# Banded attention scores taken for a pair of heads on 64 queries, masks taken by block, one exponential over two banks

**Trace summary.** How to read it: one execution, slowest core, us unless ns; L and a number is a source line. 1 busy time by engine, 2 the same in 40 slices (tenths; PEclk the granted TensorE clock), 3 DMA queues, 4 the chain that set the end, 5 groups by cost and what they waited for, 6 DMA issues and landing times.

```text
span 2491.3 us, 52836 instructions
## 1 busy us (share of the span) xinstructions
PE 2356.3 (95%) x15748; PEld 1881.1 (76%) x15749; DVE 1701.4 (68%) x4644; ACT 1105.3 (44%) x2072; POOL 1319.0 (53%) x1589
## 2 busy tenths in 40 slices
PE   6799999999999999999999999999999999997998
PEld 5577777777777777777777777777777777766776
DVE  5577777667766777777667766777777667753664
ACT  1244444444444444444444444444444444434654
POOL 2255555555555555555555555555555555552776
PEclk8699999999999999999999999999999999998999
DMA  6134444444444435445434434444444434442553
GB/s 159 17 81 104 103 102 103 96 93 87 89 88 89 88 89 103 103 102 103 96 92 88 88 89 88 89 89 103 103 102 103 96 92 87 88 84 98 187 187 103
DMA packets 149708, 245.99 MB, mean 99 GB/s; under 512 B 35234, under 2 KB 90914, under 8 KB 149666
## 3 DMA queue, kind: packets, MB, share of 16 engines
q1 hardware_dynamic: 136996, 211.93, 40.4%
q0 software_dynamic: 12672, 33.58, 3.7%
HBM read 58.72 MB, written 52.43 MB: 45 GB/s over the span
## 4 chain that ended last, share of the span: by engine, by line
PE 72%; DVE 14%; issue 9%; POOL 2%; SPq 1%; ACT 1%; DMA 1%; DVEq 0%; POOLq 0%; ACTq 0%
PE ffn_bank L1458 15%; PE ffn_bank L1309 14%; PE score_bank L1475 10%; PE mix_bank L1493 9%; PE score_bank L1407 6%; DVE row_max L1064 5%; PE mix_bank L1309 4%; DVE score_bank L1058 4%; PE score_bank L1309 4%; PE score_bank L1338 2%; DVE stats L841 2%; POOL out_rows L664 1%; PE ffn_bank L1646 1%; PE mix_bank L1416 1%; PE mix_bank L1365 1%
## 5 line engine op out<-in xcount | busy, mean ns | idle before, releaser
L727 ACT ACTIVATE probs<-score_bank 128x512 f32<-128x512 f32 (+1 forms) x1024 | 468.6, 549 | 242.5 <-PE score_bank L1475 239.5
L608 POOL TENSOR_SCALAR_AFFINE_SELECT probs<-probs 128x768 f32<-128x768 f32 x512 | 480.9, 968 | 137.5 <-ACT probs L727 137.1
L1458 PE MATMUL ffn_bank<-w,hidden 128*128 128x256 f32 x2048 | 482.8, 379 | 0.0
L1058 DVE COPY_PREDICATED score_bank<-wraps,score_bank 128x254 f32<-128x254 uint32 x1024 | 384.5, 421 | 114.4 <-PE score_bank L1407 104.2
L1458 PEld LDWEIGHTS ffn_bank<-w,hidden 128*128 128x128 f32 x2048 | 370.3, 190 | 42.9
L1064 DVE TENSOR_REDUCE row_max<-score_bank 128x2 f32<-128x258 f32 x1024 | 386.9, 421 | 0.0
L1407 PE MATMUL score_bank<-k_stack,q_pad 96*128 96x256 f32 (+1 forms) x2048 | 349.3, 297 | 35.8 <-DVE row_max L1064 26.5
L1407 PEld LDWEIGHTS score_bank<-k_stack,q_pad 96*128 96x128 f32 x2048 | 296.1, 193 | 99.7 <-DVE row_max L1064 58.8
L713 ACT ACTIVATE hidden<-ffn_bank,b_col 128x512 f32<-128x512 f32 x256 | 176.5, 690 | 371.4 <-PE ffn_bank L1309 327.9
L1475 PE MATMUL score_bank<-q_pad,k_stack 98*128 98x512 f32 (+1 forms) x1024 | 316.7, 414 | 1.3 <-DVE row_max L1064 0.8
L527 POOL TENSOR_TENSOR per_tile<-per_tile,minus_half 128x4 f32<-128x4 f32 x32 | 33.3, 1041 | 494.8 <-DVE per_tile L1045 494.8
(11 more groups left out here) (197 smaller groups left out, 3990.5 us busy)
## 6 DMA issues: line engine op xcount, KB each, us to landing
q_pad<-q_h SPq DMA_DIRECT2D x512, 128.0 KB, 2.4
k_stack<-k_h SPq DMA_DIRECT2D x512, 64.0 KB, 2.1
q_pad<-q_l SPq DMA_DIRECT2D x256, 128.0 KB, 2.4
attended<-shape_constants SPq DMA_DIRECT2D x32, 544.0 KB, 10.4
x_in<-in_L_attn_x SPq DMA_DIRECT2D x32, 512.0 KB
k_stack<-k_l SPq DMA_DIRECT2D x256, 64.0 KB, 2.0
hidden<-attended SPq DMA_DIRECT2D x18, 512.0 KB, 4.0
ctxT<-attended SPq DMA_DIRECT2D x8, 512.0 KB, 4.2
```

Of the source, the lines that this page charges most:

```text
L608: done = nc.gpsimd.affine_select(out=part, in_=part, compare_op=ALU.is_ge, fill=0.0, base=0 if sign == 1 else WINDOW - P, pattern=[[0, n], ...
L727: nc.scalar.activation(probs[:, p % 4, 4 * P * kc:4 * P * kc + n], score_bank[kc][:, 0:n], ACT.Exp, scale=SCALE).then_inc(exp_done, 1)
L1058: nc.vector.copy_predicated(keys[:, :, 0:P - 1], wraps[:, 0:P - 1].unsqueeze(1).broadcast_to([P, 2, P - 1]), keys[:, :, P + 1:2 * P]).then ...
L1458: last = mm(bank[:, D * (t % 2):D * (t % 2) + D], hidden[:, m, P * t:P * t + P], w2[:, m, :], start=m == 0, stop=m == NM - 1)
```

**Starting point.**

- time, median of 3 runs: 2490.78 us (2489.34 to 2493.04)
- the profiled execution: its own time: 2493.07 us
- its span: 2491.3 us
- mean granted TensorE clock: 0.98
- TensorE busy (PE): 2356.3 us, 95%
- VectorE busy (DVE): 1701.4 us, 68%
- GpSimd busy (POOL): 1319.0 us, 53%
- ScalarE busy (ACT): 1105.3 us, 44%
- one pass of the loop, by the chain: 68.0 us (from 1004.56 to 1072.54)

**Reference program.**

```python
h = layer_norm(x, ln1_w, ln1_b)
q, k, v = (h @ Wq + bq), (h @ Wk + bk), (h @ Wv + bv)        # each split in 16 heads of 16
band = (j > i) | (i - j > 128)
scores = einsum('blhd,bmhd->bhlm', q, k) * scale + where(band, NEG_INF, 0)
ctx = einsum('bhlm,bmhd->blhd', softmax(scores), v)
x = x + ctx @ Wo + bo
x = x + gelu(layer_norm(x, ln2_w, ln2_b) @ W1 + b1) @ W2 + b2
...
x = x + block(_layernorm(x))
x = x + expert_of_position(_layernorm(x)) 
```

**Change tried.** Four things change together. The queries of a pair of heads are laid out by 64: 64 queries of one head beside the same 64 of the other (`q_h`, `q_l`, `q_pad`). A first-score product then has 128 columns of weights (64 queries of both heads) by up to 192 keys instead of 128 queries of one head by up to 256; there are still four a head, and the predicated copy folds 64 keys into place instead of 127. The row maxima come out with the two heads on the partitions, so one transposition takes the place of four, and ScalarE copies 64 rows of 128 instead of 16 of 512. The exponential runs over two adjoining banks (1024 and then 768 columns) instead of four times over one. GpSimd masks each block of 128 keys by itself, two `affine_select` of 256 elements a block, six a pair instead of two of 768, starting as soon as the block's exponential is done, and the context product waits by block. In the loop the second half of the q projection goes ahead of the values, the first scores and a part of `down` ahead of the output projection, and VectorE's `outputs(d, 1)` ahead of head 3's maximum.

```diff
--- before.py
+++ after.py
...
+    parts["wraps_half"] = (np.arange(HALF)[None, :] <= r[:, None] % HALF).astype(np.float32)
...
-        score_bank = [ctx.enter_context(nc.psum_tensor(f"score_bank{i}", [P, 512], F32)) for i in range(4)]
+        score_banks = ctx.enter_context(nc.psum_tensor("score_banks", [P, 4 * 512], F32))
+        score_bank = [score_banks[:, 512 * i:512 * i + 512] for i in range(4)]
...
-        q_h = sb("q_h", [P, KD, 2, L], F32R)
-        q_l = sb("q_l", [P, KD, 2, L], F32R)
+        q_h = sb("q_h", [P, KD, NTH, 2, HALF], F32R)
+        q_l = sb("q_l", [P, KD, NTH, 2, HALF], F32R)
-        q_pad = sb("q_pad", [P, NPAIR, 2, L], F32R)
+        q_pad = sb("q_pad", [P, NPAIR, 2 * L], F32R)
-        maxT = ctxT[0:16, 0:2, :]
+        maxT = ctxT[:, 0, 0:P]
-        row_max = sb("row_max", [P, NT, NH])
-        max_parts = sb("max_parts", [P, NT, 2, 2, NH // 2], F32R)
-        inv_sum = sb("inv_sum", [P, NT, NH])
+        row_max = sb("row_max", [P, NPAIR, NTH])
+        max_parts = sb("max_parts", [P, 2, 2, NPAIR // 2 * NTH], F32R)
+        inv_sum = row_max[:, :, :].rearrange("p a b -> p (a b)").rearrange("p (t h) -> p t h", t=NT)
...
             def masks(b):
                 for p in range(NPAIR):
-
-                    until(pool, exp_done, b, NT * (p + 1))
-                    apart(pool, "Pool")
-                    blocks = probs[:, p % 4, 0:12 * P].rearrange("p (a h q) -> p a h q", h=2, q=P)
-                    same, after = blocks[:, :, 0, :], blocks[:, :, 1, :]
-
-                    for part, n, sign in ((same, 6, 1), (after, 6, -1)):
-                        done = nc.gpsimd.affine_select(
-                            out=part, in_=part, compare_op=ALU.is_ge, fill=0.0,
-                            base=0 if sign == 1 else WINDOW - P, pattern=[[0, n], [sign, P]],
-                            channel_multiplier=-sign)
-                    done.then_inc(probs_ready, 1)
+                    for kc in range(NT - 1):
+
+                        until(pool, exp_done, b, NT * p + kc + 1)
+                        apart(pool, "Pool")
+                        block = probs[:, p % 4, 4 * P * kc:4 * P * (kc + 1)].rearrange(
+                            "p (s i h r) -> p s i h r", s=2, h=2, r=HALF)
+                        for s, sign in ((0, 1), (1, -1)):
+                            done = nc.gpsimd.affine_select(
+                                out=block[:, s], in_=block[:, s], compare_op=ALU.is_ge, fill=0.0,
+                                base=0 if sign == 1 else WINDOW - P,
+                                pattern=[[sign * HALF, 2], [0, 2], [sign, HALF]], channel_multiplier=-sign)
+                        done.then_inc(probs_ready, 1)
             pool.wait_ge(pool_step, 6)
             norm1(0)
...
             def max_out(b, half):
-                nc.scalar.activation(maxT[:, half, :], mix_bank[half][0:16, :], ACT.Copy).then_inc(maxT_done, 1)
+                rows = slice(64 * half, 64 * half + 64)
+                nc.scalar.activation(maxT[rows, :], mix_bank[half][rows, 0:P], ACT.Copy).then_inc(maxT_done, 1)
             def exps(b, p):
-                for kc in range(NT):
-                    until(act, sT_ready, b, NT * p + kc + 1)
-                    if kc % 2 == 0 and p >= 4 and p % 2 == 0:
-
-                        until(act, ctx_half, b, p - 4 + kc // 2 + 1)
-                    n = 4 * P if kc < NT - 1 else 2 * P
-                    nc.scalar.activation(probs[:, p % 4, 4 * P * kc:4 * P * kc + n], score_bank[kc][:, 0:n],
-                                         ACT.Exp, scale=SCALE).then_inc(exp_done, 1)
+                for half in range(2):
+                    until(act, sT_ready, b, NT * p + 2 * half + 2)
+                    if p >= 4 and p % 2 == 0:
+
+                        until(act, ctx_half, b, p - 4 + half + 1)
+                    n = 8 * P if half == 0 else 6 * P
+                    nc.scalar.activation(probs[:, p % 4, 8 * P * half:8 * P * half + n],
+                                         score_banks[:, 1024 * half:1024 * half + n],
+                                         ACT.Exp, scale=SCALE).then_inc(exp_done, 2)
             def weights_out():
...
                 if b is not None:
                     values(b, 0)
+                    q_hi(b, 1)
                     values(b, 1)
+                    k_hi(b, 1)
                 if c is not None:
                     round_banks(c, cT_ready, mix_bank, cn_h, cTh_done)
-                if b is not None:
-                    q_hi(b, 1)
-                    k_hi(b, 1)
                 if c is None:
                     act.wait_ge(loaded, 16 * NLOAD)
                     nc.scalar.activation(route[0:DPOS, 8:16], route[0:DPOS, 0:NE], ACT.Sign).then_inc(sign_done, 1)
...
                 until(dve, exp_done, b, NT * (p + 1))
                 apart(dve, "DVE")
-                last = probs[:, p % 4, 12 * P:14 * P].rearrange("p (a q) -> p a q", q=P)
-                nc.vector.copy_predicated(last, wraps[:, :].unsqueeze(1).broadcast_to([P, 2, P]),
-                                          zeros[:, :].unsqueeze(1).broadcast_to([P, 2, P])).then_inc(last_ready, 1)
+                last = probs[:, p % 4, 12 * P:14 * P].rearrange("p (i h r) -> p i h r", h=2, r=HALF)
+                for h in range(2):
+                    done = nc.vector.copy_predicated(last[:, :, h, :], wraps[:, :].rearrange("p (i r) -> p i r", r=HALF),
+                                                     zeros[:, :].rearrange("p (i r) -> p i r", r=HALF))
...
                 nc.vector.tensor_scalar(var2[:, :], mv2[:, :, 1], EPS, None, ALU.add).then_inc(mv2_ready, 1)
             def head_max(b, h):
+
                 until(dve, s_ready, b, h + 1)
                 apart(dve, "DVE")
-                if h in NO_KEYS:
-
-                    nc.vector.memset(score_bank[2 * (h % 2)][:, 0:P], MASKED).then_inc(no_keys, 1)
-                    until(dve, no_keys, b, NO_KEYS.index(h) + 1)
+                p, s = h // 2, h % 2
+                if h == 0:
+
+                    nc.vector.memset(score_bank[0][:, 0:P], MASKED).then_inc(no_keys, 1)
+                    nc.vector.memset(score_bank[0][:, 2 * P:2 * P + HALF], MASKED).then_inc(no_keys, 1)
+                    until(dve, no_keys, b, 2)
                     apart(dve, "DVE")
                 for u in range(2):
-                    keys = score_bank[2 * (h % 2) + u][:, :].rearrange("p (t k) -> p t k", t=2)
-
-                    nc.vector.copy_predicated(keys[:, :, 0:P - 1],
-                                              wraps[:, 0:P - 1].unsqueeze(1).broadcast_to([P, 2, P - 1]),
-                                              keys[:, :, P + 1:2 * P]).then_inc(merged, 1)
+                    keys = score_bank[2 * s + u][:, :].rearrange("p (t k) -> p t k", t=2)
+
+                    nc.vector.copy_predicated(keys[:, :, 0:HALF],
+                                              wraps_half[:, :].unsqueeze(1).broadcast_to([P, 2, HALF]),
+                                              keys[:, :, P:P + HALF]).then_inc(merged, 1)
                 for u in range(2):
-                    keys = score_bank[2 * (h % 2) + u][:, :].rearrange("p (t k) -> p t k", t=2)
+                    keys = score_bank[2 * s + u][:, :].rearrange("p (t k) -> p t k", t=2)
                     until(dve, merged, b, 2 * h + u + 1)
-                    last = nc.vector.tensor_reduce(row_max[:, 2 * u:2 * u + 2, h], keys[:, :, 0:P + 1], AX_X, ALU.max)
+                    i = 4 * s + 2 * u
+                    last = nc.vector.tensor_reduce(row_max[:, p, i:i + 2], keys[:, :, 0:P], AX_X, ALU.max)
                 last.then_inc(max_done, 1)
             def max_split(b, half):
                 until(dve, max_done, b, 8 * half + 8)
-                src = row_max[:, :, 8 * half:8 * half + 8]
-                nc.vector.tensor_copy(max_parts[:, :, half, 0, :], src).then_inc(maxhi_step, 1)
+                src = row_max[:, 4 * half:4 * half + 4, :].rearrange("p a b -> p (a b)")
+                nc.vector.tensor_copy(max_parts[:, half, 0, :], src).then_inc(maxhi_step, 1)
                 until(dve, maxhi_step, b, half + 1)
-                nc.vector.tensor_tensor(max_parts[:, :, half, 1, :], src, max_parts[:, :, half, 0, :].bitcast(F32),
+                nc.vector.tensor_tensor(max_parts[:, half, 1, :], src, max_parts[:, half, 0, :].bitcast(F32),
                                         ALU.subtract).then_inc(parts_done, 1)
             def outputs(c, u):
...
                     output_bias()
                 if c is not None:
                     normalise(c)
-                if c is not None:
-                    rest_of_banks(c, mix_bank, cn_h, cTh_done, cn_l, cTl_done)
                 if b is not None:
                     q_lo(b, 1)
                     k_lo(b, 1)
+                if c is not None:
+                    rest_of_banks(c, mix_bank, cn_h, cTh_done, cn_l, cTl_done)
                 if c is not None:
```

(84 more changed lines are left out.)

**Predicted.** TensorE was taken to set the pace, busy nearly all of each 68 us pass. Terms: -1.7 - 0.7 + 1.2 = -1.2 us a pass, some 31 passes, -37 us: 2454 us, likeliest range 2395 to 2530.

**Effect.** Faster: a run takes 1.7% less time than it did.

The changed kernel takes 2449.62 us (median of 4 runs, 2448.72 to 2451.64) beside 2491.49 us for the kernel before: a ratio of 0.9834, 95% interval 0.9817 to 0.9851, or 42 us less. One pass of the loop falls from 68.0 to 66.55 us by the chain (1002.09 to 1068.64, between the third score products of two neighbouring passes; the 68.0 us of before lie between two copies of the saved context).

A forecast was written before the change was run, and what follows sets the result against it.

The forecast's parts named there:

- TensorE sets the pace and its visible waits, 1.7 us a pass, go: TensorE's waits for saved context, row maxima and feed-forward output, 45.3 us over 26 passes, all go: -1.7 us a pass.
- The wait for the row maximum goes: TensorE's wait for row maxima goes, eased by halving the elements of VectorE's predicated copy; part of the 1.7 us.
- Six transpositions a pass go, 0.7 us: On TensorE, six of the eight row-maximum transpositions a pass go, at 0.11 us each: 0.7 us a pass.
- Narrower products give little: On TensorE, four score products of 192 columns should also take about 0.48 us, as if weight loading set the time.
- The strongest way to slower: Score products of 192 columns take 0.17 us, not 0.12; 64 add 3.3 us a pass, near 2555 us; chance of slower 0.28.
- GpSimd gives back 1.2 us a pass: Twelve masks at 0.47 us take 5.6 us, 0.8 over the pace; half regained, 1.2 us a pass at the last context products.
- Fewer, longer exponentials are worth little: On ScalarE, merged exponentials gain little while GpSimd paces that stage; no figure was put in the sum.

**Why the prediction was right, and where it was right for the wrong reason.**

The forecast was 2454 us, a change of -37 us, and the time is 2449.62 us, -42 us. The main cause of the gain is VectorE's folding copy, the predicated copy ahead of each row maximum, which the forecast named only in passing. With the copies back at 256 elements, on top of score products back at their former width, the kernel takes 2494.24 us (ratio 1.0022), and with the wide products alone 2453.98 us (0.9848). The copies carry what lies between, 40 us by the medians and 43 us by the ratios, nearly the whole gain; the other parts nearly cancel.

That the sum came so close is luck: two pairs of its errors hid each other. The copy is worth 1.3 us a pass where its wait was taken at 0.56, and the new order 0.6 where its two waits were taken at 1.2. GpSimd costs next to nothing where 1.2 us were put down, and the merged exponentials cost 1.0 us where they were taken as worth little.

Undone one at a time from the changed kernel (ratio to the kernel before; the changed kernel's is 0.9834):

| set back | time, us | ratio | what the part is worth |
|---|---|---|---|
| folding copies and product width | 2494.24 | 1.0022 | saves 47 us |
| product width alone | 2453.98 | 0.9848 | saves 3 us, within the intervals |
| order of work | 2468.03 | 0.9911 | saves 19 us |
| one transposition for four | 2461.34 | 0.9876 | saves 10 us |
| masks by block | 2453.70 | 0.9852 | saves 4 us, hardly clear |
| merged exponentials | 2417.42 | 0.9705 | costs 32 us |

The parts with a clear effect sum to 47 + 19 + 10 - 32 = 44 us, near the 42 measured.

The chain of the kernel before showed where the copy's price comes from. From 1034.4 to 1045.8 us it runs on VectorE, with only short gaps between its pieces, and VectorE was busy 11.21 of these 11.40 us:

```profile
1033.85 0.49 PE score_bank L1407 x4
...
1035.14 0.77 DVE row_max L1064 x2
...
1039.02 0.42 DVE stats L841
1039.43 0.41 DVE score_bank L1058 x2
...
1045.34 0.43 DVE row_max L1064
1045.81 0.73 PE score_bank L1407 x4
```

Point by point:

- *TensorE sets the pace and its visible waits, 1.7 us a pass, go.* The size was wrong for the row maximum. Its visible wait before was 14.6 us over 26 passes, 0.56 us a pass; the shorter copy alone is worth at least 40 us over some 31 passes, 1.3 us a pass. The list of waits counts only TensorE's idle time. Matmul ends are modelled, and in the stretch above TensorE shows as busy 11.39 of 11.40 us while the chain runs on VectorE. Going back to the long copies adds 14.6 us of visible waits to the list, again 0.56 us a pass, and 1.3 us a pass to the time. The 32 copies of a pass gave back 0.13 us each, 4.2 us; not quite a third of it shortened the pass.
- *The wait for the row maximum goes.* It did not. One wait of 0.84 us a pass stays, at the third score product, because the chain now reaches it through the output projection, the second norm's statistics and the first head's maximum. The new order was to take away the waits for the saved context and the feed-forward output, 1.2 us a pass, and is worth 19 us of the run's time, 0.6 us a pass: with the former order (2468.03 us) the wait for the saved context returns in full (21.1 us over 26 passes) while the one for the maximum halves (11.2 for 22.7).
- *Six transpositions a pass go, 0.7 us.* Right in mechanism, half in size: four transpositions in place of one cost 10 us, 0.3 us a pass. One of the two places had a wait behind it that the work filled: the transposed score product after it takes 0.83 us instead of 1.17.
- *Narrower products give little.* Right. Four products of up to 192 keys take 0.43 us against 0.48, 0.107 each, whether the four have 64, 128, 192 and 192 columns or 192 each, and width alone is worth 3 us. That the loading of the weights sets the time fits this, but no run changed the weights' columns. The Trainium skill's page "TensorE: Matmul & The Clock Gate", section "LDWEIGHTS (loading the stationary operand)", gives a load as its columns divided by 1.2, in ns, whatever the contraction depth; for 128 columns that is an estimate of 107 ns, and the trace agrees with 0.43 us for four. The strongest way to slower, time by the column at the 128-wide product's rate, did not come about. Its 0.17 us for 192 columns was a little low as well: 1.5 times 0.12 us is 0.18.
- *GpSimd gives back 1.2 us a pass.* The step that failed. The last stage, from the first transposed score product to the last context product, did grow by 1.0 us, so the number looked right, but GpSimd is not the cause: with two masks a pair again the kernel is not faster (2453.70 us). The mask of 256 elements was estimated at 0.47 us and shows 0.43 in the record, but in a row they take 0.39 us. So twelve take 4.6 us, inside the 4.85 us that two pairs of heads took before and that the forecast had them overrun, and all 48 end 1.5 us before the last context product.
- *Fewer, longer exponentials are worth little.* They cost 32 us, the largest price in the change: with four exponentials a pair the kernel takes 2417.42 us, and the stage takes 22.52 us instead of 23.53. An exponential over two banks starts only when both products are in and frees both banks only at its end, where TensorE needs them for the next pair. The chain of the stage has pieces of 1.03 and 0.82 us on ScalarE, and none with four; the waits of TensorE's weight loads for the exponentials are 125.8 us over the run, and 74.3 us with four. What merging saves is small, because exponentials overlap: a pair takes 1.73 us in two and 1.85 us in four. The Trainium skill's page "ScalarE: Activation LUTs", section "What ACT_TABLE_LOAD costs", has 186 ns plus 0.833 ns an element for an ACTIVATE with immediate scale and bias, and an overlap of about 93 ns back to back; by that two fewer instructions save an estimated 0.19 us a pair, and the rows here show 0.12.

Not settled: how the gain of the order would change with four exponentials, and whether long copies with narrow products would cost the same 40 us; neither was run. Nor was VectorE's own mask of the last block set back, which the change splits in two (465 ns each, for one of 612); TensorE's list of waits does not name it.

**What to carry to other kernels.**

Read which engine the chain runs on in each stretch before pricing a wait by TensorE's idle time: here 0.56 us a pass of visible waits stood for 1.3 us. When a producer and a consumer pass buffers back and forth, merging two operations across two buffers saves little (0.12 us a pair here) and holds each buffer longer (1.02 us for two banks, against 0.62 for one). Where the producer waits for buffers, try it cut first: here that was 32 us faster. And a forecast that comes true has to be taken apart all the same: this change is better without one of its parts.

**What the runs showed of the hardware that was not expected.**

With 128 columns of weights, four score products of 64, 128, 192 and 192 columns took 0.43 us, as four of 192 did, 0.107 us each. Exponentials of 512 columns, recorded at 599 to 616 ns each, came out at a faster pace in a row: nine of 512 and three of 256 columns (417 ns each in the record) took 5.35 us together, where their records sum to 6.8 us. GpSimd's mask took 429 ns for 256 elements and 968 ns for 768 in the record, but 48 of the short ones ran in 18.58 us, 0.39 us each.
